# A per-batch matrix product with residual: groups of six batches in three regions instead of groups of four in five

## What was changed

A group has six batches (a run of 48 KB for each partition), the last one four; SBUF holds three regions of six slots, 18 instead of 20. x and the output become flat arrays in DRAM, as the last group is shorter, and the host lays x out by these groups. Load and store of a full group are 6 MB each; there are eleven groups instead of sixteen. The last group's four stores stay one per batch. What the compute engines do is untouched.

```diff
-    GROUP = 4
+    GROUP = 6
...
-    GROUPS = 5
+    GROUPS = 3
     SLOTS = GROUPS * GROUP
+    NGROUPS = -(-BATCH // GROUP)
+    LAST = BATCH - (NGROUPS - 1) * GROUP
...
-        def slots_of(s):
-            return xs[:, s * GROUP:(s + 1) * GROUP, :].rearrange("c g t -> c (g t)")
+        def size(g):
+            return LAST if g == NGROUPS - 1 else GROUP
+
+        def slots_of(g):
+            s = g % GROUPS
+            return xs[:, s * GROUP:s * GROUP + size(g), :].rearrange("c g t -> c (g t)")
+
+        def run_of(dram, g):
+            start = g * GROUP * C * T
+            return dram[start:start + size(g) * C * T].rearrange("(c r) -> c r", c=C)
...
                     sp.wait_ge(x_out[s], 16 * (g // GROUPS))
-                sp.dma_start(slots_of(s), x[g, :, :]).then_inc(x_in[s], 16)
+                sp.dma_start(slots_of(g), run_of(x, g)).then_inc(x_in[s], 16)
...
                 act.wait_ge(half1_added, (g + 1) * GROUP)
-                act.dma_start(out[g, :, :], slots_of(s)).then_inc(x_out[s], 16)
-            for n in range(GROUP):
-                b = BATCH - GROUP + n
+                act.dma_start(run_of(out, g), slots_of(g)).then_inc(x_out[s], 16)
+            for n in range(LAST):
+                b = BATCH - LAST + n
                 act.wait_ge(half1_added, b + 1)
-                act.dma_start(out[NGROUPS - 1, :, n * T:(n + 1) * T],
+                act.dma_start(run_of(out, NGROUPS - 1)[:, n * T:(n + 1) * T],
                               xs[:, b % SLOTS, :]).then_inc(x_out_last, 16)
```

More of the change, by code:

```diff
@@ L20, in cond_resid_kernel @@
     ALU = mybir.AluOpType
-    NGROUPS, C, RUN = x.shape
-    GROUP = 4
-    T = RUN // GROUP
-    BATCH = NGROUPS * GROUP
+    BATCH, C, T = 64, 128, x.shape[0] // (64 * 128)
+    GROUP = 6
     S1 = 16
@@ L29, in cond_resid_kernel @@
     HALF = T // 2
-    GROUPS = 5
+    GROUPS = 3
     SLOTS = GROUPS * GROUP
-    assert C == 128 and HALF == 2 * BANK
+    NGROUPS = -(-BATCH // GROUP)
+    LAST = BATCH - (NGROUPS - 1) * GROUP
+    assert w.shape[2] == C and HALF == 2 * BANK and LAST == 4
     ctx = ExitStack()
@@ L190, in _ @@
                 act.wait_ge(x_out[s], 16 * len(range(s, NGROUPS - 1, GROUPS)))
-            act.wait_ge(x_out_last, 16 * GROUP)
+            act.wait_ge(x_out_last, 16 * LAST)
 def kernel(x, itok_B_0_30, itok_B_0_15, L0_cond_weights, L1_cond_weights):
@@ L199 @@
     B, C, T = x.shape
-    group = 4
+    group = 6
+    x = np.asarray(x)
+    groups = [slice(b, min(b + group, B)) for b in range(0, B, group)]
     arrays = {
-        "x": np.ascontiguousarray(np.asarray(x).reshape(B // group, group, C, T).transpose(0, 2, 1, 3)
-                                  .reshape(B // group, C, group * T)),
+        "x": np.concatenate([x[g].transpose(1, 0, 2).reshape(-1) for g in groups]),
         "idx": np.pad(np.stack([np.asarray(itok_B_0_30), np.asarray(itok_B_0_15)], axis=1), ((1, 1), (0, 0))),
@@ L213 @@
     out = run_bass_kernel_spmd(nc, [arrays], core_ids=[0]).results[0]["out"]
-    return np.ascontiguousarray(out.reshape(B // group, C, group, T).transpose(0, 2, 1, 3)).reshape(B, C, T)
+    parts = np.split(out, [g.stop * C * T for g in groups[:-1]])
+    return np.concatenate([p.reshape(C, -1, T).transpose(1, 0, 2) for p in parts])
```

## The program it belongs to

```python
# x (64, 128, 2048) f32; L0 weights (32, 128, 128); L1 weights (16, 128, 128)
x = x + einsum('bct,bcd->bdt', x, L0[itok_B_0_30])
x = x + einsum('bct,bcd->bdt', x, L1[itok_B_0_15])
```

## The kernel as it stood

| | us |
|---|---|
| median of three runs | 326.17 |
| the profiled execution, its own time | 325.32 |
| span of the profiled execution | 323.6 |
| TensorE busy (matmul) | 252.3 |
| VectorE busy | 176.4 |
| GpSimd busy | 35.4 |
| 4 MB load, issue to landing (median) | 33.9 |
| 4 MB store, issue to landing (median) | 43.5 |

### Profiler output for the unedited kernel

How to read it: one execution, slowest core, us unless ns; L and a number is a source line. 1 busy time by engine, 2 the same in 40 slices (tenths; PEclk the granted TensorE clock), 3 DMA queues, 4 the chain that set the end, 5 groups by cost and what they waited for, 6 DMA issues and landing times.

```text
span 323.6 us, 2091 instructions
## 1 busy us (share of the span) xinstructions
PE 252.3 (78%) x642; PEld 118.2 (37%) x642; DVE 176.4 (55%) x195; POOL 35.4 (11%) x137
## 2 busy tenths in 40 slices
PE   0069999999989859696895979869698894989800
PEld 0034444444444324343342434324243341434300
DVE  2506777677775716466363666717467471665700
POOL 0011111111111101111010110101101010010000
PEclk9999999999999979999798999979989997899955
DMA  7999999999999999999999999999999999999997
GB/s 304 470 397 450 454 389 411 429 454 426 417 450 440 405 450 446 401 446 454 397 444 454 401 442 454 409 433 454 427 417 450 437 409 451 442 399 450 450 389 296
DMA packets 5337, 137.46 MB, mean 425 GB/s; under 512 B 593, under 2 KB 594, under 8 KB 594
## 3 DMA queue, kind: packets, MB, share of 16 engines
q1 hardware_dynamic: 2592, 70.26, 50.8%
q10 hardware_dynamic: 2738, 67.11, 48.2%
HBM read 70.26 MB, written 67.11 MB: 425 GB/s over the span
## 4 chain that ended last, share of the span: by engine, by line
DMA 74%; PE 19%; DVE 2%; SPq 0%; issue 0%
DMA xs<-x 37%; DMA out<-xs 37%; PE ps_x L141 18%; DVE xs L159 2%; PE ps_ab L123 1%; SPq L80 0%; SPq L78 0%
## 5 line engine op out<-in xcount | busy, mean ns | idle before, releaser
L141 PE MATMUL ps_x<-xs,m 128*128 128x512 f32 x512 | 245.2, 624 | 36.8 <-DMA xs<-x 36.8
L159 DVE TENSOR_TENSOR xs<-ps_x,xs 128x1024 f32<-128x1024 f32 x128 | 156.8, 1225 | 120.0 <-PE ps_x L141 120.0
L141 PEld LDWEIGHTS ps_x<-xs,m 128*128 128x128 f32 x512 | 97.4, 201 | 139.3 <-issue 87.7
L105 POOL COPY aT<-w0T_sb 128x128 f32 x65 | 19.3, 296 | 264.1 <-issue 241.6
L123 PEld LDWEIGHTS ps_ab<-bi,aT 128*128 128x128 f32 x130 | 25.0, 194 | 47.6 <-issue 30.2
L123 PE MATMUL ps_ab<-bi,aT 128*128 128x128 f32 x130 | 25.8, 281 | 16.9 <-POOL bi L106 16.9
L153 DVE TENSOR_TENSOR m<-ps_ab,ident 128x128 f32<-128x128 f32 x65 | 18.3, 281 | 2.6 <-PE ps_ab L123 2.6
L106 POOL COPY bi<-w_sb 128x128 f32 x65 | 19.3, 296 | 0.0
L148 DVE TENSOR_TENSOR w0T_sb<-ident,w0T_sb 128x4096 f32<-128x4096 f32 x1 | 4.4, 4426 | 2.5 <-DMA w0T_sb<-w 2.5
L148 DVE TENSOR_TENSOR w_sb<-ident,w_sb 128x2048 f32<-128x2048 f32 x1 | 2.3, 2294 | 5.7 <-DMA w_sb<-w 5.7
L93 POOL TENSOR_SCALAR_AFFINE_SELECT ident<-ident 128x128 f32<-128x128 f32 x1 | 0.3, 294 | 0.2 <-POOL ident L91 0.2
## 6 DMA issues: line engine op xcount, KB each, us to landing
xs<-x SPq DMA_DIRECT2D x16, 4096.0 KB, 33.9
out<-xs ACTq DMA_DIRECT2D x15, 4096.0 KB, 43.5
out<-xs ACTq DMA_DIRECT2D x4, 1024.0 KB, 17.7
w0T_sb<-w SPq DMA_DIRECT2D x1, 2048.0 KB, 9.3
w_sb<-w SPq DMA_DIRECT2D x1, 1024.0 KB, 4.8
idx_sb<-idx ACTq DMA_DIRECT2D x1, 0.5 KB
```

What stands on the lines that cost most here:

```text
L105: nc.gpsimd.tensor_copy(aT[:, k, :], w0T_sb[:, bass.ds(subject, 1), :].rearrange("c a d -> c (a d)"))
L141: last = nc.tensor.matmul(ps_x[:, h, n * BANK:(n + 1) * BANK], m[:, b % 2, :], xs[:, s, col:col + BANK], start=True, stop=True)
L159: return nc.vector.tensor_tensor(xh, ps_x[:, h, :], xh, ALU.add)
```

## Forecast, written ahead of the run

The prediction took the DMA engines, at 432 GB/s, to bound the kernel. To 326.2 us it added 2 for the start and 0.5 for the end, nothing for the steady state, and wrote 328.5 us, range 324 to 336.

## On the chip

Change in run time: +2.6%.

The changed kernel takes 335.69 us, the median of six runs (332.73 to 340.61); the kernel before, run beside it again, 328.0 us (325.48 to 330.89). The ratio is 1.026, 95% interval 1.0222 to 1.0298: slower. Single executions of both differ by more than 1.5%, and the ratios here leave the disturbed ones out, so they don't equal the ratio of two medians. The profiled execution took 333.2 us with a span of 331.5, 7.9 us more than before.

A forecast was written before the change was run, and what follows sets the result against it.

The forecast's parts named there:

- What bounds the kernel: Whole kernel: DMA engines at 432 GB/s, 318 us for 137.46 MB; it can lose only where they run dry.
- Longer runs: Transfers: every byte stays, so larger runs can win only by a higher rate than 432 GB/s.
- The start: First store near 51 us; store 0 alone until about 67; load 3 waits for its landing, a gap of some 2 us.
- The loss that was feared while one queue is alone: Start, while store 0 is alone until about 67 us: perhaps another gap besides that of some 2 us.
- The steady state: Turns of a region, 87 us: compute 22, store and load 58, leaving 7 us; both queues keep work, no idle time.
- strongest way to the slower side: Steady state: landing and issue eat the 7 us; some eight turns run dry 1 to 2 us each, giving 337 us.
- The end: Last stores: 6 MB instead of 4 ahead of four of 1 MB, queue drains at the same rate; 0 to 1 us.
- The sum: Whole kernel: 326.2 us plus 2 and 0.5, written as 328.5 us, the same within 2%.
- The chance of slower: Whole kernel: slower 0.20, beside same 0.77 and faster 0.03.

## Looking back

### Why the prediction was wrong

The main cause of the measured outcome: the changed kernel issues a store only when six batches are added instead of four, so three times a store lands before the next one is issued (at 70.75, 159.84 and 248.24 us). The first time the DMA engines run dry, 15 of the 16 for at least 3.0 us (68.74 to 71.71 us), and the rate is low behind it; the two later times (near 160 and 250 us) packets stay under way but take longer, 2.25 us instead of 1.8 at 160 to 170 us. With every store of the changed kernel issued in halves, and nothing else altered, the ratio to the kernel before fell from 1.026 to 1.0066 (interval 1.0034 to 1.0099).

- What bounds the kernel: it was said to be the DMA engines at about 432 GB/s, so that time can be lost only where they run dry. Right as to the bound: in the undisturbed stretch of 90 to 155 us the changed kernel moved 434 GB/s, the one before 435. But "only where they run dry" was too narrow: at 160 to 170 us they were busy at a share of 0.97 and moved 339 GB/s. The Trainium skill, "DMA: Bandwidth & Descriptors", section "Where 436 GB/s comes from", gives 435.2 GB/s as the ceiling of the SBUF ports. The 433 to 435 GB/s of the undisturbed stretches agree with it; they lie above the limit of about 358 GB/s that the same section puts on transfers between HBM and SBUF, and for this one core the measured rate decides.
- Longer runs could win only by a higher rate: right, and they did not raise it. With the same points of issue and runs of 24 KB the same stretch showed 434 GB/s, and the ratio was 1.0246 against 1.026.
- The start: the prediction saw the first store issued near 51 us (51.04 in the trace), store 0 through near 67 us (68.74, but for one packet that ends at 70.26) and load 3 released only by its landing (issued at 70.75). Right in mechanism; the term of some 2 us was too small. The trace lost 5.4 us of bytes there, and put back alone, with only the later stores halved, this hole cost 3.5 us in time (ratio 1.0175 against 1.0066; its own window gives 4.2 us). The idle time is 3.4 us on average over the 16 engines. The last of the 15 stands idle for 3.0 us: 1.5 for the last packet of one engine, 0.5 until the load is issued, 1.0 until its first packet starts. What the prediction left out is that the rate doesn't return at once: 339 GB/s over 71 to 80 us, another 1.9 us. Store 1 comes later still, at 72.98 us, as it needs twelve batches. The loss that was feared while one queue is alone did not come: a packet of store 0 alone took 1.82 us, as with both queues. The Trainium skill, "DMA: Bandwidth & Descriptors", section "Anatomy of one DMA — SWDGE (gpsimd) path", puts a fixed cost of about 2.0 us on a transfer of its path, most of it the wait for the receipt of the last write. The transfers here are issued from another path; between the end of a store's last packet and the issue of the load that waits for it the trace of the changed kernel has 0.5 us here and 2.1 us at the landing of 159.84 us.
- The steady state is the step that failed: of a turn of 87 us, the time until a region comes round again, compute, store and load leave 7 us, and so "both queues keep work, so I expect no idle time there". The term was nothing. But the 7 us are an average over a turn, and the store queue was empty from 159.84 to 163.74 us and from 248.24 to 252.35. The trace shows steps of 1.3 and 1.2 us at 155 to 175 and 245 to 265 us, and with the stores after the first two in halves both went (424 and 433 GB/s instead of 393 and 416). They cost 2.8 us in time (1.026 against 1.0175). The prediction had this as its strongest way to the slower side, but as eight turns that run dry for 1 to 2 us; the trace shows two steps, and longer packets rather than idle engines.
- The end was booked at 0 to 1 us; the three losses named above leave it nothing in the profiled execution of 333.2 us, so that term held there. It isn't shown for longer ones: with runs of 24 KB and the same points of issue, an execution of 338.02 us moved 282 GB/s over 300 to 310 us, some 3.5 us lost.
- The sum, 326.2 + 2 + 0.5, was written as 328.5 us and is 328.7. It fell short of the median of 335.69: the measured time lay at the very top of the range of 324 to 336 us, and the forecast of no change within 2% was wrong. The chance of slower, 0.20, was too small for a kernel that by the prediction's own count had 7 us left of a turn of 87, where it had 43 of 97 before (97 - 15 - 39).

Three rivals fell. It is not the fewer slots: the kernel before with 16 slots in four regions of four took 1.0006 of its time. It is not the run length: with runs of 24 KB at the same points of issue the ratio was 1.0246. It is not TensorE's clock, which falls in the longer waits: with filler matmuls in the waits the granted clock over 90 to 155 us rose from 0.84 to 0.97, and the ratio stayed at 1.0247, though the first matmuls of two groups still ran at a lowered clock there.

Open: the 0.7% that remain with all stores halved. The loads still come by six batches there; a kernel with both in smaller pieces wasn't tried. With only the later stores halved, 175 to 265 us shows almost no such loss (431 and 433 GB/s), though the stores there come in the same halves. Why packets take longer near 160 and 250 us isn't shown either, only that this goes when the stores come in halves; with the filler matmuls the step at 155 to 175 us stayed although the store went out 2.6 us earlier; it still came 0.9 us after the landing of the store ahead. Nor is the number of regions separated from the size of the groups: no run has three regions of four.

### What to carry to other kernels

In a kernel bound by transfers, count the bytes that are under way at each moment when the next issue depends on a landing or on a whole group of compute, at the start above all: the queues run dry where that sum reaches zero before the next release, and the time is not made up later. Check too that each store is issued before the one ahead of it lands. Coarser groups with the same memory make the first release later and the margin thinner; here stores in smaller pieces than the groups that are loaded gave back 1.9 of 2.6 points. A positive slack over a whole turn doesn't show that the queues stay filled in it.

### What the runs showed of the hardware

Runs of 24, 32 and 48 KB moved at one rate over 90 to 155 us, 434 to 435 GB/s with both queues filled (430 where loads of 48 KB ran beside stores of 24 KB). After the idle gap the rate did not come back at once: in the window of 71 to 72 us 737 KB, that is 15 packets of 48 KB, started, and their share of 2.49 gives 2.49 x 16 / 15 = 2.7 us each, where the 16 packets started at 66 to 67 us took 1.82 us each. Over the whole of 71 to 80 us it is 62 packets at 1.04 x 9 x 16 / 62 = 2.4 us each. The same slow packets came near 160 us with next to no gap, 2.25 us each. So part of the first hole's price lies behind it, and an idle gap read off the packets is less than what it costs.
